# Segment sums of a graph kernel in four 128x32 column tiles, with a block's 28 destination one-hots from one comparison

## The chip, the cores and the metric

The kernel runs on one core of one Trainium2 chip. The metric is the device time of one launch in microseconds (us), median of three runs. Engines are named as in the profile: PE (TensorE matmuls), PEld (TensorE weight loads), DVE (VectorE), ACT (ScalarE), POOL (GpSimd), SP (SyncE, which issues transfers).

## The reference

A graph network over 12,500 nodes with 64 features and 212,500 edges: four residual layers, each followed by a layer norm. In three of them a node gets the sum (or the mean) of the features of its neighbours; the fourth aggregates both ways along the edges. What matters here is this part:

```
segment_sum(x[src], dst, N)        # and with src and dst exchanged
h = relu(mean @ w_l.T + b_l + x @ w_r.T)
x = layernorm(x + layer(x))
```

The third layer runs an MLP on every edge. It has its own pass (`edge_pass`), which the change does not touch.

## The kernel before

**Where the change lies.** After a set-up and a sort of the edges, the program runs five times through `cell_pass` (line 1416): for the layers "mean", "sage1", "sage2", and, behind the edge pass, "bwd" and "both". Each `cell_pass` makes `x[src]` and the sum by destination with matmuls against one-hot matrices.

**The work of a pass.** The nodes are 98 blocks of 128. The edges into one block lie in 25 quads of 128 slots, and a quad has four cells of 32 slots. Values are carried as three bf16 parts side by side (`wide` = 192 columns, 193 with a column of ones in the layers that count, "mean" and "bwd").

- DVE, `sel` (line 1554): for block d it compares 3200 row numbers with the lane, which gives the gather one-hots `hot` (line 1558), and then makes 28 one-hots `pick` of 128x128 for the destinations (line 1562: one for the block's own rows, two for spilled edges, 25 for the quads), each by its own instruction that counts up `pick_ready`. Both buffers are double.
- PE, `gather(m)` (line 1670): a batch of four quads. Each quad is four matmuls with 32 weight columns each, one to each quarter of the partitions of `ps_rows` (line 1679), so 16 per batch.
- ACT, `body` (line 1646): copies a batch from PSUM, as bf16, to `got` (line 1651), and counts up `copied`. `ps_rows` is double, `got` fourfold.
- PE, `segment(m)` (line 1684): per quad one matmul with 128 weight columns, that adds to `ps_sum` of the block (line 1701). At a block's first quad three more come ahead: the own rows (line 1697, from `parts3` at an address from a register) and the spills (line 1699).
- DVE, `finish` (line 1586): folds the three parts of `ps_sum` into one (lines 1594, 1605), in counting layers with four small instructions more (1592 to 1598).
- POOL (line 1527): once per chunk of seven blocks it copies the chunk's rows (line 1538; in "bwd" line 1533).
- `CellWork` (line 1156): per chunk, spread over the next chunk's batches, the node matmuls (lines 1210, 1228, 1235), their copies on ACT (1219) and, where there is a norm, a chain on DVE.

**What sets the order.** All of it is written by hand and bound by semaphores. A block has 6.25 batches, and a loop body holds two chunks: 14 blocks, 88 batches. PE's order is gather(m), segment(m-1), gather(m+1), segment(m). gather(m) waits for copied(m-2), segment(m) for copied(m). DVE's order is sel(d), finish(d-1), node work; sel(d) waits for the gathers and segment sums of block d-2, whose buffers it takes. The first body of a pass is written out, the other six are a loop:

```
def body(i, first=False):
    for m in range(BODY_BATCHES):
        gather(i, m)
        if m > 0 or not first:
            segment(i, m - 1)
        if m >= CHUNK_BATCHES or not first:
            work.tensor(pe, 2 * i + m // CHUNK_BATCHES - 1, m % CHUNK_BATCHES, both_rows, summed)
```

Of the kernel before, what the change touches and what calls it, by code (L numbers as in the profile page):

```python
# [7 lines left out]
ALU = mybir.AluOpType  # L8
# [1142 lines left out]
def column(t, at, n=1):  # L1151

    return t[:, bass.ds(at, n)] if not isinstance(at, int) else t[:, at:at + n]
# [262 lines left out]
def cell_pass(nc, k, table, layer):  # L1416
# [4 lines left out]
    with stage(nc) as (ctx, sem):  # L1421
# [8 lines left out]
            [sem(f"c_low_ready{e}") for e in range(2)])  # L1430
        fetched, cleared, go = sem("c_fetched"), sem("c_cleared"), sem("c_go")
        work = CellWork(nc, k, ctx, sem, layer)
# [6 lines left out]
        def piece(n):  # L1439
            at[0] += n  # L1440
            return words[:, at[0] - n:at[0]]
# [67 lines left out]
        def _(pool):  # L1509
# [17 lines left out]
            def body(i):  # L1527
                for h in range(2):
                    c = 2 * i + h
                    if reverse:  # L1530
                        pool.wait_ge(summed, (c + 1) * CT)
                        pool.sem_inc(go)
                        pool.tensor_copy(t3(column(k.h, c * CW, CW)), mean_rows).then_inc(turned, 1)
                    else:
                        after(pool, work.turned, c * (2 * work.units) - 2 * (work.units - 1))
                        pool.sem_inc(go)
                        own_from = k.h if layer in ("sage2", "both") else k.x
                        pool.tensor_copy(own_rows, t3(column(own_from, c * CW, CW))).then_inc(summed, 1)  # L1538

            body(0)  # L1540
            with pool.Fori(1, NCH // 2) as i:
                body(i)

        @block.vector
        def _(dve):
# [5 lines left out]
            split(dve, 0)  # L1551
            dve.wait_ge(columns_ready, SPILLS)
# [112 lines left out]
        def _(pe):  # L1665
            pe.wait_ge(low_ready[1], (len(own(1)) if fresh else 0) + 1)
            if fresh:
                pe.wait_ge(low_ready[0], len(own(0)))

            def gather(i, m):  # L1670
                n = i * BODY_BATCHES + m
# [12 lines left out]
            def segment(i, m):  # L1684
                n = i * BODY_BATCHES + m
                quads = quads_of(m) if m >= 0 else [(d - PAIR, q) for d, q in quads_of(BODY_BATCHES - 1)]
                pe.wait_ge(copied, n + 1)
                pe.wait_ge(pick_ready, OPS * (i * PAIR + quads[-1][0]) + 1 + SPILLS + quads[-1][1] + 1)
                for s, (d, q) in enumerate(quads):
                    out = ps_sum[d % 2][:, 0:wide]  # L1690
                    if q == 0:
                        after(pe, freed, i * PAIR + d - 1)
                        pe.sem_inc(go)
                        at = i * PAIR + d
                        mine = (k.parts3[:, bass.ds(at, 1), 0:wide].rearrange("p o f -> p (o f)")
                                if not isinstance(at, int) else k.parts3[:, at, 0:wide])
                        pe.matmul(out, pick[d % 2][:, 0, :], mine, start=True, stop=False)
                        for h in range(SPILLS):
                            pe.matmul(out, pick[d % 2][:, 1 + h, :], spill_parts[:, h, 0:wide],  # L1699
                                      start=False, stop=False)  # L1700
# [852 lines left out]
```

## Time and profile before

| | |
|---|---|
| median of 3 runs | 7571.95 us (7569.15 to 7574.66) |
| the profiled execution | 7565.63 us, span 7563.8 us |
| PE busy, share of the span | 5245.1 us, 69%, 75735 matmuls |
| DVE busy | 4931.1 us, 65% |
| ACT busy | 2829.6 us, 37% |
| the five cell passes, from the first gather one-hots | 798, 701, 824, 669 and 733 us, 3725 in all |

In the profile a row of the timeline says when a run of equal instructions starts, how long until its end, the engine, the line, what it writes and reads, how many, and in brackets how long the engine idled before it and what ended that. "issue" is time for which the profile shows no release. A mean in nanoseconds is the duration of one instruction; several can be under way at once. Ends of matmuls are modelled, so starts are the better clock.

### The profile page before, as it was taken

To read this page: it belongs to the slowest core of one execution; us is meant where nothing else is said; L and a number is where in the kernel's file an instruction comes from. 1 tells how busy PE (TensorE), PEld (TensorE's weight loads), DVE (VectorE), ACT (ScalarE), POOL (GpSimd) and SP (SyncE) were. 2 spreads that over 40 slices of the span, in tenths; PEclk is the share of its full clock that TensorE was granted. 3 is DMA by queue.
4 is the path that set the end of the run, shared out by engine and by line. 5 is a ranking of instruction groups with operands and counts; after the bars stand their busy time and mean duration, and the time that the engine had idled before them with its cause. 6 is when DMAs were issued, how large, how long until landed. Compare 5 with 4: busy or idle time off the path is not lost. (4 is left out here: it accounts for less than half of the span.)

```text
span 7563.8 us, 215822 instructions
## 1 busy us (share of the span) xinstructions
PE 5245.1 (69%) x75735; PEld 3593.4 (48%) x75735; DVE 4931.1 (65%) x22363; ACT 2829.6 (37%) x3960; POOL 2960.9 (39%) x3969
## 2 busy tenths in 40 slices
PE   1444444688866999899975655555555679989888
PEld 0222222355533555565644555455555545555555
DVE  4666666888989888887762222222222279989888
ACT  0000000466645776666640000000000057766666
POOL 3999999300001000100007777777777720000000
PEclk8666666799987999899885565665666689999999
DMA  3000000222213333222222222222222223333332
GB/s 45 6 6 6 6 6 6 72 103 100 101 68 104 120 121 121 96 102 97 102 67 52 55 53 55 54 53 54 53 54 54 54 95 120 122 115 118 116 115 96
DMA packets 410225, 556.32 MB, mean 74 GB/s; under 512 B 289377, under 2 KB 292641, under 8 KB 409334
## 3 DMA queue, kind: packets, MB, share of 16 engines
q1 hardware_dynamic: 282692, 475.10, 19.3%
q0 software_dynamic: 53600, 54.86, 3.8%
q10 hardware_dynamic: 73042, 14.13, 0.9%
q8 instruction: 602, 9.86, 0.5%
q14 instruction: 289, 2.37, 0.1%
HBM read 520.42 MB, written 17.33 MB: 71 GB/s over the span
## 5 line engine op out<-in xcount | busy, mean ns | idle before, releaser
L1651 ACT CAST room<-c_ps_rows 128x768 bf16<-128x768 f32 (+1 forms) x3080 | 2462.0, 801 | 1218.2 <-PE c_ps_rows L1679 1112.4
L1562 DVE TENSOR_SCALAR room<-iota,bench 128x128 bf16<-128x128 bf16 x13720 | 2283.9, 248 | 0.2 <-issue 0.2
L1679 PE MATMUL c_ps_rows<-yw_nm,room 128*32 128x192 bf16 (+1 forms) x49000 | 1645.2, 255 | 404.6 <-DVE room L1558 306.3
L1008 POOL DMA_INDIRECT bench<-table_pre,idx x1661 | 1615.7, 973 | 597.4 <-issue 490.9
L1701 PE MATMUL c_ps_sum<-room 128*128 128x192 bf16 (+1 forms) x12250 | 1672.0, 255 | 125.9 <-ACT room L1651 11.4
L1679 PEld LDWEIGHTS c_ps_rows<-yw_nm,room 128*32 128x32 bf16 x49000 | 911.2, 97 | 927.0 <-issue 790.1
L1701 PEld LDWEIGHTS c_ps_sum<-room 128*128 128x128 bf16 x12250 | 917.7, 100 | 711.8 <-DVE room L1562 369.6
L914 DVE TENSOR_TENSOR yw_nm<-ps_attr,bench 128x512 f32<-128x512 f32 x208 | 143.8, 691 | 1481.9 <-DMA bench<-table_pre,idx 1481.9
L906 PE MATMUL ps_attr<-mats,yw_nm 64*128 64x64 f32 x3328 | 407.0, 418 | 907.5 <-DVE yw_nm L914 898.0
L906 PEld LDWEIGHTS ps_attr<-mats,yw_nm 64*128 64x128 f32 x3328 | 374.0, 320 | 970.2 <-issue 970.2
L1072 ACT ACTIVATE yw_nm<-yw_nm 128x512 f32<-128x512 f32 x208 | 131.0, 630 | 1841.4 <-DVE yw_nm L914 1841.4
L442 POOL TENSOR_TENSOR yw_nm<-yw_nm 128x104 bf16<-128x104 bf16 x1900 | 803.3, 459 | 23.5
L640 PE MATMUL s_ps_rank<-yw_nm,upper 128*128 128x416 bf16 x500 | 267.2, 534 | 751.1 <-POOLq L447 747.2
L1105 PE MATMUL ps_seg<-bench,yw_nm 128*64 128x128 f32 x3322 | 723.1, 408 | 0.0
L1105 PEld LDWEIGHTS ps_seg<-bench,yw_nm 128*64 128x64 f32 x3322 | 653.9, 220 | 24.4
L536 DVE SCALAR_TENSOR_TENSOR bench<-yw_nm,s_ps_rank 128x104 bf16<-128x104 bf16 x2000 | 374.6, 258 | 402.8 <-PE s_ps_rank L643 402.8
L1538 POOL COPY room<-h_nm 128x448 f32 (+1 forms) x28 | 16.4, 586 | 1455.8 <-PE n_ps_turn L1210 1455.8
L1538 POOL COPY room<-x_nm 128x448 f32 (+1 forms) x28 | 17.0, 607 | 1401.9 <-PE n_ps_turn L1210 1401.9
L1558 DVE TENSOR_SCALAR room<-room,lane 128x3200 bf16<-128x3200 bf16 x490 | 517.5, 1056 | 29.4 <-PE c_ps_rows L1679 12.5
L640 PEld LDWEIGHTS s_ps_rank<-yw_nm,upper 128*128 128x128 bf16 x500 | 70.0, 140 | 842.0 <-POOLq L447 764.4
L711 ACT CAST small<-s_ps_cells 104x64 bf16<-104x64 f32 x100 | 21.3, 213 | 1175.6 <-PE s_ps_src L664 694.1
L454 POOL TENSOR_TENSOR yw_nm<-yw_nm 128x1280 bf16<-128x1280 bf16 x100 | 330.1, 3301 | 42.2 <-POOL yw_nm L442 32.5
(299 smaller groups left out, 4512.9 us busy)
## 6 DMA issues: line engine op xcount, KB each, us to landing
room<-cell_src_rows SPq DMA_DIRECT2D x392, 800.0 KB, 4.2
room<-cell_dst_rows SPq DMA_DIRECT2D x98, 800.0 KB, 4.2
yw_nm<-in_attr SPq DMA_DIRECT2D x208, 256.0 KB, 2.8
bench<-table_pre,idx POOLq DMA_INDIRECT x1661
yw_nm<-room SPq DMA_DIRECT2D x100, 60.0 KB, 2.3
idx<-in_cols SPq DMA_DIRECT2D x208, 8.0 KB
first<-in_first SPq DMA_DIRECT2D x208, 0.5 KB
table_x<-x_nm SPq DMA_DIRECT2D x14, 224.0 KB, 2.4
```

The costliest lines, as they stand in the source:

```text
L442: last = pool.tensor_tensor(target, sums[b][:, t, :], hot[u][:, t, :], ALU.add)
L454: pool.tensor_tensor(value[b], slot[b].unsqueeze(2).to_broadcast([P, SPAN, 2, CELL]), span[u][:, 1:3, :].rearrange("p f t -> p t f").unsqu ...
L536: last = dve.scalar_tensor_tensor(junk[:, t_, :], hot[u][:, t_, :], 1.0, rank_bank(j)[:, at_:at_ + HOT], ALU.mult, ALU.mult, accum_out=ran ...
L640: pe.matmul(out, k.upper[:, :], hot[u][:, tiles, :], start=True, stop=False)
L906: mm = pe.matmul(ps[:, h * 512 + q * D:h * 512 + (q + 1) * D], attr[h * D:(h + 1) * D, q * P:(q + 1) * P], mat(k, "We_edge", h * D), start ...
L1008: pool.indirect_dma_start(k.gath[b][:, t, 0:D], None, table[0:NP, :], bass.IndirectOffsetOnAxis(ap=k.idx[b][:, t:t + 1], axis=0)).then_inc ...
L1105: mm = pe.matmul(ps_seg[u % 2][0:D, 0:WINDOW], rows[:, halves[t], :], k.oneh[u % 2][:, t, :], start=t == 0, stop=t == tiles_of(j, u) - 1)
L1558: dve.tensor_scalar(hot[b], rows16[b], k.lane1[:, 0:1], None, ALU.is_equal).then_inc(hot_ready, 1)
L1562: dve.tensor_scalar(pick[b][:, q, :], k.iota1[:, :], columns[:, j, q:q + 1], None, ALU.is_equal).then_inc(pick_ready, 1)
L1651: act.copy(got[m % 4][:, 0:BATCH * wide].rearrange("p (a c) -> p a c", a=2), ps_rows[m % 2][:, :].rearrange("p (a c) -> p a c", a=2)[:, :, ...
L1679: mm = pe.matmul(ps_rows[m % 2][c * CELL:(c + 1) * CELL, at:at + wide], hot[d % 2][:, cell * CELL:(cell + 1) * CELL], k.parts3[:, cell, 0: ...
L1701: mm = pe.matmul(out, pick[d % 2][:, 1 + SPILLS + q, :], got[m % 4][:, s * wide:(s + 1) * wide], start=False, stop=q == QUADS - 1)
```

## The change

- The 28 comparisons of a block become one `tensor_tensor` of 128x3584 bf16 elements (line 1582 of the changed kernel): the column numbers of the 28 one-hots, repeated 128 times, against a table `lanes`, which holds each lane number 28 times and is written once per pass (line 1572). `pick` is now laid out (lane, column), so that the 32 weight columns of a matmul lie 28 elements (56 bytes) apart. `columns` becomes bf16. `pick_ready` counts once per block.
- Every matmul of the segment sums becomes four with 32 weight columns, each to its quarter of `ps_sum`: 112 in a block in place of 28. The multiplied rows are the same for the four.
- The block's own rows are no longer read by PE from an address in a register. POOL copies them, 128x193 or 128x192 bf16 per block, to one of two buffers `mine` (line 1538 of the changed kernel), once the segment sums of block d-2 are done, and PE waits for `mine_ready`. POOL's copy of a chunk's rows moves behind the third of these copies (in "bwd" behind the second of the next chunk), and PE's writes to `go` are gone.

```diff
-        pick = [piece(OPS * P).rearrange("p (q n) -> p q n", n=P) for _ in range(2)]
+        pick = [piece(OPS * P).rearrange("p (n q) -> p n q", q=OPS) for _ in range(2)]
...
-        columns = corner(CT * OPS).rearrange("p (t q) -> p t q", q=OPS)
+        columns = corner(CT * OPS // 2).bitcast(BF16).rearrange("p (t q) -> p t q", q=OPS)
+        lanes = corner(OPS * P // 2).bitcast(BF16).rearrange("p (n q) -> p n q", q=OPS)
...
+        mine = [corner(PITCH // 2).bitcast(BF16) for _ in range(2)]
...
                 for h in range(2):
                     c = 2 * i + h
-                    if reverse:
...
+                    for d in range(h * CT, (h + 1) * CT):
+                        n = i * PAIR + d
+                        after(pool, segmented, i * BODY_BATCHES + batch_of(d - 2) + 1)
                         pool.sem_inc(go)
...
+                        pool.tensor_copy(mine[d % 2][:, 0:wide], own_part).then_inc(mine_ready, 1)
+                        if not reverse and d % CT == 2:
+                            rows(c)
+                        if reverse and d % CT == 1 and (h > 0 or not isinstance(i, int)):
+                            rows(c - 1)
...
+            dve.tensor_copy(lanes, k.iota1[:, :].unsqueeze(2).to_broadcast([P, P, OPS])).then_inc(columns_ready, 1)
+            dve.wait_ge(columns_ready, SPILLS + 1)
...
                 after(dve, segmented, i * BODY_BATCHES + batch_of(d - 2) + 1)
                 j = d % CT
-                for q in range(OPS):
-                    dve.tensor_scalar(pick[b][:, q, :], k.iota1[:, :], columns[:, j, q:q + 1], None, ALU.is_equal
-                                      ).then_inc(pick_ready, 1)
+                dve.tensor_tensor(pick[b], columns[:, j, :].unsqueeze(1).to_broadcast([P, P, OPS]), lanes,
+                                  ALU.is_equal).then_inc(pick_ready, 1)
...
+                return pick[d % 2][:, c * CELL:(c + 1) * CELL, q]
...
                 pe.wait_ge(copied, n + 1)
-                pe.wait_ge(pick_ready, OPS * (i * PAIR + quads[-1][0]) + 1 + SPILLS + quads[-1][1] + 1)
+                pe.wait_ge(pick_ready, i * PAIR + quads[-1][0] + 1)
...
                         after(pe, freed, i * PAIR + d - 1)
-                        pe.sem_inc(go)
...
-                        pe.matmul(out, pick[d % 2][:, 0, :], mine, start=True, stop=False)
+                        pe.wait_ge(mine_ready, i * PAIR + d + 1)
+                        for c in range(QUAD):
+                            pe.matmul(out[c * CELL:(c + 1) * CELL, :], hot_of(d, 0, c), mine[d % 2][:, 0:wide],
+                                      start=True, stop=False)
...
-                    mm = pe.matmul(out, pick[d % 2][:, 1 + SPILLS + q, :], got[m % 4][:, s * wide:(s + 1) * wide],
-                                   start=False, stop=q == QUADS - 1)
+                    for c in range(QUAD):
+                        mm = pe.matmul(out[c * CELL:(c + 1) * CELL, :], hot_of(d, 1 + SPILLS + q, c),
+                                       got[m % 4][:, s * wide:(s + 1) * wide], start=False, stop=q == QUADS - 1)
```

PE's order in the loop body of the first pass, two batches with no block's start in them. ISA and REGISTER_ALU are steps of PE's sequencer; `c_copied` is the count of ACT's copies. Before:

```order
L1679 MATMUL c_ps_rows_2162<-yw_nm,room 32x193 [waits c_copied_2130,c_hot_ready_2127]
L1679 MATMUL c_ps_rows_2162<-yw_nm,room 32x193 x15
L1687 REGISTER_ALU
L1688 REGISTER_ALU [waits c_copied_2130]
L1701 MATMUL c_ps_sum_2165<-room 128x193 [waits c_pick_ready_2128]
L1701 MATMUL c_ps_sum_2165<-room 128x193 x3
```

The same batches in the changed kernel:

```order
L1703 MATMUL c_ps_rows_2162<-yw_nm,room 32x193 [waits c_copied_2130,c_hot_ready_2127]
L1703 MATMUL c_ps_rows_2162<-yw_nm,room 32x193 x15
L1711 REGISTER_ALU
L1726 MATMUL c_ps_sum_2165<-room 32x193 [waits c_pick_ready_2128,c_copied_2130]
L1726 MATMUL c_ps_sum_2165<-room 32x193 x15
```

The segment sum's four matmuls are now 16, and the wait for `c_copied` has gone from a step of the sequencer to the first matmul. The start of a block (the own rows, then the spills) in PE's order, before:

```order
L1688 ISA [waits c_copied_2130]
L1701 MATMUL c_ps_sum_2164<-room 128x193 [waits c_pick_ready_2128]
L1697 ISA [waits c_freed_2132]
L1697 MATMUL c_ps_sum_2165<-yw_nm,room 128x193
L1699 MATMUL c_ps_sum_2165<-bench,room 128x193 x2
L1701 MATMUL c_ps_sum_2165<-room 128x193 x3
```

and changed:

```order
L1726 MATMUL c_ps_sum_2164<-room 32x193 [waits c_pick_ready_2128,c_copied_2130]
L1726 MATMUL c_ps_sum_2164<-room 32x193 x3
L1719 MATMUL c_ps_sum_2165<-bench,room 32x193 [waits c_mine_ready_2146,c_freed_2132]
L1719 MATMUL c_ps_sum_2165<-bench,room 32x193 x3
L1723 MATMUL c_ps_sum_2165<-bench,room 32x193 x8
L1726 MATMUL c_ps_sum_2165<-room 32x193 x12
```

Six matmuls are 28 here (4, 4, 8 and 12), and the sequencer's steps between them are gone.

## Rows read from the trace of the kernel before

**Rows 1.** Windows, the five passes: length, busy times (instructions), clock, DMA share, GB/s.

```profile
1410.00:2208.00 798.00, 681.62 (x12808) 428.30 (x12812) 721.13 (x3591) 503.47 (x654) 8.17 (x14) 0.92 0.28 101
2338.00:3039.00 701.00, 650.47 (x12784) 411.27 (x12784) 618.25 (x3106) 497.87 (x639) 8.06 (x14) 0.97 0.34 120
3079.00:3903.00 824.00, 766.89 (x13373) 493.44 (x13373) 676.91 (x3236) 521.37 (x716) 8.28 (x15) 0.93 0.29 102
6123.00:6792.00 669.00, 612.55 (x12481) 377.73 (x12481) 628.02 (x3370) 490.77 (x612) 12.39 (x14) 0.98 0.33 121
6807.00:7540.00 733.00, 656.67 (x12821) 415.80 (x12822) 660.46 (x3209) 500.66 (x655) 8.75 (x16) 0.97 0.34 114
```

**Rows 2.** Groups by line: count | busy us, mean ns of one | idle before, what ended it.

```profile
L1651 ACT CAST room<-c_ps_rows 128x768 bf16<-128x768 f32 (+1 forms) x3080 | 2462.0, 801 | 1218.2 <-PE c_ps_rows L1679 1112.4
L1562 DVE TENSOR_SCALAR room<-iota,bench 128x128 bf16<-128x128 bf16 x13720 | 2283.9, 248 | 0.2 <-issue 0.2
...
L1701 PEld LDWEIGHTS c_ps_sum<-room 128*128 128x128 bf16 x12250 | 917.7, 100 | 711.8 <-DVE room L1562 369.6 <-issue 266.9 <-ACT room L1651 70.0
L1679 PEld LDWEIGHTS c_ps_rows<-yw_nm,room 128*32 128x32 bf16 x49000 | 911.2, 97 | 927.0 <-issue 790.1 <-DVE room L1558 129.0 <-ACT room L1651 0.8
```

**Rows 3.** Timeline in the loop of "sage1": start us, us, engine, line, count [idle before].

```profile
2446.47 1.69 ACT L1651 CAST room<-c_ps_rows 128x768 bf16<-128x768 f32 x2 [2.88 <-PE c_ps_rows L1679]
...
2447.39 0.28 PEld L1701 LDWEIGHTS c_ps_sum<-room 128*128 128x128 bf16 x4 [0.31 <-DVE room L1562]
...
2447.82 0.29 PEld L1679 LDWEIGHTS c_ps_rows<-yw_nm,room 128*32 128x32 bf16 x16 [0.16 <-issue]
...
2448.39 1.70 ACT L1651 CAST room<-c_ps_rows 128x768 bf16<-128x768 f32 x2 [0.24 <-PE c_ps_rows L1679]
```

**Rows 4.** Timeline in the written-out first body of "sage2".

```profile
3087.91 1.69 ACT L1651 CAST room<-c_ps_rows 128x768 bf16<-128x768 f32 x2 [0.29 <-PE c_ps_rows L1679]
...
3088.76 0.28 PEld L1701 LDWEIGHTS c_ps_sum<-room 128*128 128x128 bf16 x4 [0.24 <-ACT room L1651]
```

**Rows 5.** Timeline: the next copy after rows 4, and the first two of the pass.

```profile
3089.76 0.80 ACT L1651 CAST room<-c_ps_rows 128x768 bf16<-128x768 f32 x1 [0.16 <-PE c_ps_rows L1679]
...
3082.27 1.50 ACT L1651 CAST room<-c_ps_rows 128x768 bf16<-128x768 f32 x2 [4.16 <-PE c_ps_rows L1679]
```

**Rows 6.** Timeline in "sage1": a batch of segment sums on PE.

```profile
2448.28 0.51 PE L1701 MATMUL c_ps_sum<-room 128*128 128x192 bf16 x4
```

**Rows 7.** Timeline, "sage1": PE's starts of two blocks, then DVE through one block.

```profile
2620.89 0.25 PE L1697 MATMUL c_ps_sum<-yw_nm,room 128*128 x1
...
2627.12 0.25 PE L1697 MATMUL c_ps_sum<-yw_nm,room 128*128 x1
...
2615.80 1.05 DVE L1558 TENSOR_SCALAR room<-room,lane 128x3200 bf16<-128x3200 bf16 x1
2616.77 4.64 DVE L1562 TENSOR_SCALAR room<-iota,bench 128x128 bf16<-128x128 bf16 x28
...
2622.16 1.05 DVE L1558 TENSOR_SCALAR room<-room,lane 128x3200 bf16<-128x3200 bf16 x1
```

**Rows 8.** Waits: total us, times, longest us.

```profile
PEld c_ps_sum L1701 <- DVE room L1562: 369.6, 1515, 0.6
...
PEld c_ps_rows L1679 <- DVE room L1558: 129.0, 168, 5.5
```

**Rows 9.** Groups: a DVE instruction with two tensor inputs.

```profile
L527 DVE TENSOR_TENSOR yw_nm<-yw_nm,chunk 128x2080 bf16<-128x2080 f32 x100 | 249.1, 2492 | 3.4 <-DMA yw_nm<-room 3.4
```

**Rows 10.** Timeline: PE over the end of a loop body of "sage1".

```profile
2635.64 0.29 PEld L1679 LDWEIGHTS c_ps_rows<-yw_nm,room 128*32 128x32 bf16 x16 [3.42 <-issue]
```

**Rows 11.** DMA queues of one loop body of "sage1", 2512.4 to 2615.7: PE's code queue.

```profile
q8 instruction: 17, 0.28, 1.1%
```

**Rows 12.** Groups by form: weight loads of 104 packed columns; POOL's copy of a chunk's rows.

```profile
L652 PEld LDWEIGHTS s_ps_cells<-yw_nm 128*104 128x104 bf16 x2000 | 132.5, 150 | 51.4 <-POOL yw_nm L454 30.1 <-issue 15.5
...
L1538 POOL COPY room<-x_nm 128x448 f32 x24 | 14.0, 582 | 1289.8 <-PE n_ps_turn L1210 1289.8
```

More of the change, by code:

```diff
@@ L1430, in cell_pass @@
             [sem(f"c_low_ready{e}") for e in range(2)])
-        fetched, cleared, go = sem("c_fetched"), sem("c_cleared"), sem("c_go")
+        fetched, mine_ready, go = sem("c_fetched"), sem("c_mine_ready"), sem("c_go")
         work = CellWork(nc, k, ctx, sem, layer)
@@ L1529, in body, with rows @@
                     c = 2 * i + h
-                    if reverse:
-                        pool.wait_ge(summed, (c + 1) * CT)
+                    for d in range(h * CT, (h + 1) * CT):
+                        n = i * PAIR + d
+                        after(pool, segmented, i * BODY_BATCHES + batch_of(d - 2) + 1)
                         pool.sem_inc(go)
[L1533 to L1538, printed above, removed]
+                        own_part = (k.parts3[:, bass.ds(n, 1), 0:wide].rearrange("p o f -> p (o f)")
+                                    if not isinstance(n, int) else k.parts3[:, n, 0:wide])
+                        pool.tensor_copy(mine[d % 2][:, 0:wide], own_part).then_inc(mine_ready, 1)
[3 more added lines that the diff above has]
+                            rows(c - 1)
+            def rows(c):
+                if reverse:
+                    pool.wait_ge(summed, (c + 1) * CT)
+                    pool.sem_inc(go)
+                    pool.tensor_copy(t3(column(k.h, c * CW, CW)), mean_rows).then_inc(turned, 1)
+                else:
+                    after(pool, work.turned, c * (2 * work.units) - 2 * (work.units - 1))
+                    pool.sem_inc(go)
+                    own_from = k.h if layer in ("sage2", "both") else k.x
+                    pool.tensor_copy(own_rows, t3(column(own_from, c * CW, CW))).then_inc(summed, 1)
+            if fresh:
+                pool.wait_ge(low_ready[0], len(own(0)))
+                pool.wait_ge(low_ready[1], len(own(1)) + 1)
             body(0)
@@ L1542, in _ @@
                 body(i)
+            if reverse:
+                rows(NCH - 1)
         @block.vector
@@ L1668, in _, with hot_of @@
                 pe.wait_ge(low_ready[0], len(own(0)))
+            def hot_of(d, q, c):
+                return pick[d % 2][:, c * CELL:(c + 1) * CELL, q]
             def gather(i, m):
@@ L1692, in segment @@
                         after(pe, freed, i * PAIR + d - 1)
-                        pe.sem_inc(go)
-                        at = i * PAIR + d
-                        mine = (k.parts3[:, bass.ds(at, 1), 0:wide].rearrange("p o f -> p (o f)")
-                                if not isinstance(at, int) else k.parts3[:, at, 0:wide])
-                        pe.matmul(out, pick[d % 2][:, 0, :], mine, start=True, stop=False)
-                        for h in range(SPILLS):
-                            pe.matmul(out, pick[d % 2][:, 1 + h, :], spill_parts[:, h, 0:wide],
-                                      start=False, stop=False)
-                    mm = pe.matmul(out, pick[d % 2][:, 1 + SPILLS + q, :], got[m % 4][:, s * wide:(s + 1) * wide],
-                                   start=False, stop=q == QUADS - 1)
+                        pe.wait_ge(mine_ready, i * PAIR + d + 1)
+                        for c in range(QUAD):
+                            pe.matmul(out[c * CELL:(c + 1) * CELL, :], hot_of(d, 0, c), mine[d % 2][:, 0:wide],
+                                      start=True, stop=False)
+                        for h in range(SPILLS):
+                            for c in range(QUAD):
+                                pe.matmul(out[c * CELL:(c + 1) * CELL, :], hot_of(d, 1 + h, c),
+                                          spill_parts[:, h, 0:wide], start=False, stop=False)
+                    for c in range(QUAD):
+                        mm = pe.matmul(out[c * CELL:(c + 1) * CELL, :], hot_of(d, 1 + SPILLS + q, c),
+                                       got[m % 4][:, s * wide:(s + 1) * wide], start=False, stop=q == QUADS - 1)
                 mm.then_inc(segmented, 1)
```

1 line of the change is left out of this document (removed).

## The prediction

> **What bounds the kernel now.** I read the windows of the five passes first [rows 1]: 3725 of the 7563.8 us of the span. In each, PE and DVE are both busy for 83 to 94% of the time and ACT for 63 to 73%, so a share of busy time does not tell which one sets the pace. The clock is at 0.92 to 0.98 of full speed, and the transfers keep the DMA engines at a third. The change touches nothing outside these passes. There are 5 x 98 = 490 blocks in them.
>
> The timeline of two batches tells it [rows 3]. ACT copies two batches, idles 0.24 us, copies two more; a pair takes 2448.39 - 2446.47 = 1.92 us. It closes a circle through PE:
>
> - the first copy lasts 0.80 us [rows 2] and ends at 2447.27;
> - the segment sum's first weight load starts 0.12 us later, at 2447.39;
> - the next gather's first load starts 0.43 us after that, at 2447.82;
> - the copy of that gather starts 0.57 us later. 0.80 + 0.12 + 0.43 + 0.57 = 1.92.
>
> The reader should see that ACT waits for PE and PE for ACT, since only two batches of `ps_rows` exist. 6.25 batches at 0.96 make 6.0 us, and with a block's own rows and spills PE's block takes 2627.12 - 2620.89 = 6.23 us [rows 7]. DVE's block takes 2622.16 - 2615.80 = 6.36 us there, 4.64 of it the 28 one-hots and 1.05 the gather one-hots [rows 7]. **Two circles of nearly the same length** run side by side, and shortening one alone would give little. This change shortens both.
>
> **The change, part by part.**
>
> *The segment sum's quads.* Four matmuls of a batch start within 0.51 - 0.25 = 0.26 us [rows 6, 7], 0.087 per quad. A gather's batch is four times as many instructions, of 32 columns, and takes 0.28 us between its first and last start as well: 0.29 us for its 16 loads in rows 3. I take a quad of four column tiles at the same 0.087 us, so the 112 matmuls of a block cost what the 28 did.
>
> *The change of tiling.* In the circle, four quads should take 0.35 us, and the gather's load comes after 0.43, behind 0.16 us without a load [rows 3]. Every gather-to-sum border shows that pause, and there the array goes from 32-column tiles to the full width. With one tiling it goes: -0.08 us per pair.
>
> *The wait.* The order shows the wait for `copied` moved from a step of the sequencer to the matmul itself. The written-out first bodies have it there already: copy end 3088.71, load at 3088.76 [rows 4], 0.05 us and not 0.12. The pair takes 3089.76 - 3087.91 = 1.85 us there [rows 4, 5], 0.07 less. I take -0.07.
>
> Together a pair goes from 1.92 to 1.77 us. ACT can follow: with both batches ready it took 1.50 us for two [rows 5]. Per block 3.125 x 0.15 = 0.47 us, PE's block goes to 5.8, and 490 x 0.47 = **-230 us**.
>
> *Own rows and spills.* Three quads more per block, before and after: 0. The register steps that went could give 0.1 us per block, a late `mine` could cost as much: -50 to +50 us, taken at 0. POOL's copy has 193 elements; 448 longer ones took 0.58 us [rows 12]. It is issued when the sums of block d-2 are done and needed 5.8 us later. It lies hidden; what it could collide with is DVE, by at most its own length.
>
> *The one-hots.* One instruction of 3584 elements in place of 4.64 us. With two tensor inputs, one of them four bytes wide, 2080 elements took 2.49 us [rows 9], which makes 4.3 us. The single-input comparison of packed bf16 took 1.05 for 3200 [rows 7], which makes 1.2. The new one is nearest to the latter, but reads two tensors, so I take twice that, 2.4. The Trainium skill ("VectorE: DVE Perf Modes", The perf-mode tier table) has bf16 `tensor_tensor` in SBUF at two elements per cycle, 1.9 us here; the sum would be the same.
>
> DVE's block is then 6.36 - 4.64 + 2.4 = 4.1 us against PE's 5.8. What this gives is what PE loses to DVE today: the sums' loads waited 369.6 us in 1515 pieces for one-hots, the gathers' 129.0 us in 168 [rows 8]. The pause of 0.16 us lies in most of them, so 369.6 - 1515 x 0.16 = 127 and 129.0 - 168 x 0.16 = 102 are DVE's own: 0 to -229 us. A good part of it belongs to the chains of the norms, which run on DVE once per chunk ("mean" took 97 us more than "sage1", whose PE work is the same [rows 1]) and will still hold PE up, by 1.7 us per block less. I take a third, **-75 us**.
>
> *Start of a pass.* `lanes` is 3584 elements on DVE ahead of the first one-hots, where PE waits: 1.2 to 4.3 us by the same rows. And PE's first sum waits for all 28 one-hots, not for one, but the second block's are earlier. I take 2.4 us x 5 = **+12 us** (6 to 30).
>
> *End of a loop body.* PE stands 3.42 us at each [rows 10]. That stays.
>
> Sum: -230 - 75 + 12 = -293 us. The profiled execution took 7565.6 us, 6.3 under the median of the runs shown, so 7272.6 + 6.3, or **7280 us** at the median.
>
> **The rivals.**
>
> *PE starves for code (slower).* PE's code comes by a queue of its own, 17 pieces in 103.3 us [rows 11], one per 6.1 us. A block is now 212 load-and-matmul pairs instead of 128, in 5.8 us, so a piece every 3.5 us. At the end of a loop body, where new code must come before PE goes on, it stood 3.42 us [rows 10]. If a piece is asked for too late, PE stands still for the rest of that time, 1.7 times per block. It decides from (0.47 + 0.15) / 1.7 = 0.37 us per piece (0.15 is the 75 us per block). At 0.6 us: 1.0 per block, 7565.6 + 490 x (1.0 - 0.47) + 12 + 6 = 7840 us. Against it: behind a jump nothing can have been fetched ahead, so that is the worst case.
>
> *Spread weights load slowly.* The 32 weight columns lie 56 bytes apart. No row has such a load; packed ones of 32 and 128 columns mean 97 and 100 ns [rows 2], of 104 columns 150 [rows 12]. Loads hide under the matmuls ahead of them while four take less than 0.087 us. If they set the pace at 0.107 us per quad, the circle gets 0.08 longer per pair and the block's extra quads 0.06: 0.31 us per block, and the time is 7280 + 152 = 7430 us. From 0.125 us per quad the gain is gone; four tiles that take turns would cost hundreds of us more than now. The Trainium skill ("SBUF — State Buffer", Door 1) says that an access which crosses to another 16-byte line each time pays a penalty. By that rule this rival would hold; no row here shows it.
>
> *The one-hots are no faster than 4.3 us.* DVE's block is 6.0 us, it stays the bound in the counting layers and behind every norm, the release is 0 and some 40 us of the rest are lost: 7280 + 75 + 40 = 7395 us.
>
> *The wait gains nothing.* If the first matmul in the loop wakes no sooner than today, 0.07 x 3.125 x 490 = 107 us are missing: 7387 us. The steady loop, not the first body, would show it.
>
> **How the numbers follow.** The forecast has 0.56; slow one-hots 0.09; spread weights 0.12; the wait 0.08; code, or tiles in turn, 0.12; and 0.03 that gains and new waits cancel. A measurement of this kernel can tell about 0.2%, 15 us, from no change. Faster by more: 0.56 + 0.09 + 0.12 + 0.08 = 0.85; the same 0.03; slower 0.12. The forecast's own range is 7195 (half of the remaining 154 us of DVE's bound, and a little for the register steps) to 7350. The upper end goes to 7480 to take in the cases at 7387, 7395 and 7430 with some 50 us for their unknown part. Slower cases stay outside.
>
> **What the profile will show.** Right: a pair of copies in the loop at 1.77 us (1.70 to 1.85); no 0.16 us pause between gathers and sums; the load 0.05 us after the copy's end; the comparison at 1.9 to 2.5 us; DVE idle for a quarter of the passes or more, waiting for PE; passes shorter by 45 to 80 us each, "mean" by most. Wrong: sums' matmuls more than 0.09 us apart per quad; PE idle with "issue" inside loop bodies (code); PE waiting for POOL; loads that last much longer than 97 ns.

## The result, and the profile after

The changed kernel takes **7958.59 us** at the median of four runs (7946.23 to 7966.26), the kernel before in the same comparison 7570.55 (7544.06 to 7574.66). The ratio is 1.0517, with a 95% interval from 1.0502 to 1.0532: **slower by 5.2%, 388 us**. I had forecast 7280. The rival that PE starves for code had a chance of 0.12 with others.

The page of the changed kernel: busy time and instructions of each engine, and the queues of the two engines' code.

```profile
PE 5111.3 (64%) x116895; PEld 4115.1 (52%) x116895; DVE 3677.4 (46%) x9138; ACT 2749.2 (35%) x3960; POOL 3144.0 (40%) x4459
...
q8 instruction: 933, 15.29, 0.8%
q14 instruction: 126, 1.02, 0.0%
```

Before, q8 brought 602 pieces of 9.86 MB in all, for 75735 matmuls and as many loads. There are now 82320 loads and matmuls more and 5.43 MB more, 66 bytes for each: a piece of 16 KB holds about 256 instructions.

The windows of the five passes, from the first gather one-hots to the last (columns as in [rows 1]):

```profile
1411.90:2222.60 810.70, 629.84 (x20751) 512.94 (x20751) 462.66 (x935) 481.79 (x646) 45.27 (x110) 0.93 0.28 101
2364.00:3182.40 818.40, 628.87 (x20743) 517.12 (x20747) 363.01 (x452) 475.84 (x632) 40.45 (x110) 0.92 0.30 104
3232.10:4068.90 836.80, 715.75 (x21358) 577.40 (x21358) 423.55 (x583) 500.44 (x708) 40.53 (x110) 0.92 0.29 101
6301.40:7086.60 785.20, 591.53 (x20452) 492.57 (x20452) 372.93 (x714) 471.98 (x606) 50.13 (x109) 0.92 0.29 104
7110.50:7913.50 803.00, 621.42 (x20731) 508.11 (x20735) 409.19 (x556) 475.72 (x645) 40.48 (x110) 0.93 0.30 105
```

The windows of [rows 1] are some 8 us longer, as they end behind the last one-hots. Between the same two instructions as here, the kernel before took 790, 693, 816, 661 and 724 us. Its "sage1" and "bwd":

```profile
2339.00:3032.00 693.00, 643.86 (x12645) 407.16 (x12649) 611.35 (x3072) 492.31 (x632) 7.53 (x13) 0.97 0.35 121
6124.00:6785.00 661.00, 605.82 (x12339) 373.57 (x12340) 620.37 (x3331) 485.21 (x605) 12.23 (x13) 0.98 0.34 122
```

The reader should see that all five now take about the same time, whatever else they do: those that were short lost most. "sage1" lost 125 us, "bwd" 124, "both" 79, "mean" and "sage2" 21 each, about 370 in all, nearly the whole loss. In "sage1" DVE is busy for 363 us, before 611. PE is busy for less of the time than before, and the granted clock is 0.92 where it was 0.97. An engine that does the same work in more time, less busy and at a lower clock, is waiting. The groups by line, columns as in [rows 2]:

```profile
L1671 ACT CAST room<-c_ps_rows 128x768 bf16<-128x768 f32 (+1 forms) x3080 | 2385.7, 802 | 1681.9 <-PE c_ps_rows L1703 1664.5
L1726 PE MATMUL c_ps_sum<-room 128*32 128x192 bf16 (+1 forms) x49000 | 1934.6, 269 | 412.0 <-ACT room L1671 210.5 <-issue 153.0 <-DVE room L1582 25.7
L1703 PE MATMUL c_ps_rows<-yw_nm,room 128*32 128x192 bf16 (+1 forms) x49000 | 1773.5, 260 | 622.6 <-issue 329.4 <-DVE room L1579 285.2 <-ACT room L1671 6.6
...
L1726 PEld LDWEIGHTS c_ps_sum<-room 128*32 128x32 bf16 x49000 | 1343.7, 144 | 789.1 <-ACT room L1671 553.0 <-issue 197.3
...
L1582 DVE TENSOR_TENSOR room<-bench 128x3584 bf16<-128x3584 bf16 x490 | 992.3, 2025 | 0.0
```

The comparison takes 2.02 us, and PE hardly waits for it (25.7 us). ACT waits 1664.5 us for PE where it waited 1112.4 [rows 2]. What grew most in PE's matmuls is the wait for "issue": 329.4 us ahead of gathers, 153.0 ahead of sums, and 23.5 ahead of the spills. Before, the same waits were 96.0, 5.3 and 0. The sums' waits for ACT's copies grew as well, from 11.4 to 210.5 us, some 0.2 us at a time. They are part of the circle, which between stops is no longer than forecast (below). The timeline shows what such a wait looks like. PE in the loop of "sage1":

```profile
2576.66 0.54 PE L1726 MATMUL c_ps_sum<-room 128*32 128x192 bf16 x16
2577.03 0.51 PE L1703 MATMUL c_ps_rows<-yw_nm,room 128*32 128x192 bf16 x16
2577.74 0.30 PE L1726 MATMUL c_ps_sum<-room 128*32 128x192 bf16 x1 [0.20 <-ACT room L1671]
2580.67 0.54 PE L1726 MATMUL c_ps_sum<-room 128*32 128x192 bf16 x7 [2.63 <-issue]
```

A batch of sums breaks off after its first matmul, with the operands of the other fifteen ready, and goes on 2.9 us later. An earlier stop, also in the middle of a batch, ended at 2574.30. Between the two lie 122 matmuls, 121 or 122 loads and the waits of the sequencer, which make 256 instructions in the trace. From 2557.57, where an earlier stop ends, to 2574.30 there are 1024. **The stops stand where one piece of code ends and the next begins.** All of "sage1" says the same. The changed kernel has 96 gaps of more than 0.6 us between the starts of PE's instructions there (sequencer steps counted), 161 us in all. The kernel before has 7, of 18 us. Of the 95 distances from one gap to the next, 85 are 256 instructions or a multiple of it, to within three.

The DMA view of 2574.3 to 2580.7, in 40 slices of 0.16 us, shows why this one is long:

```profile
DMA  0000995988999998953210014000000000000000
GB/s 0 0 0 0 280 240 120 400 360 360 440 400 440 360 360 320 480 240 120 80 40 40 40 51 102 0 0 0 0 0 0 0 0 0 0 0 0 0 0 0
...
q8 instruction: 1, 0.02, 1.0%
```

From 2574.9 on the rows of a block fill the DMA engines. The one piece of code is the last thing moved (102 GB/s for 0.16 us is 16 KB), at 2578.2, half a microsecond after PE had run out. PE goes on 2.5 us later.

Where no piece is missing, the circle is as short as forecast. ACT's copies and PE's first load of a sum behind one:

```profile
2575.09 1.50 ACT L1671 CAST room<-c_ps_rows 128x768 bf16<-128x768 f32 x2 [1.28 <-PE c_ps_rows L1703]
2576.89 1.50 ACT L1671 CAST room<-c_ps_rows 128x768 bf16<-128x768 f32 x2 [0.30 <-PE c_ps_rows L1703]
```

```profile
2575.94 0.38 PEld L1726 LDWEIGHTS c_ps_sum<-room 128*32 128x32 bf16 x16 [0.46 <-ACT room L1671]
2576.25 0.35 PEld L1703 LDWEIGHTS c_ps_rows<-yw_nm,room 128*32 128x32 bf16 x16
```

A pair takes 1.80 us, the load comes 0.05 us after the copy's end (2575.89), and the pause of 0.16 us at the border is gone.

### The profile page after: what moved, and what is told of

Its sections match the earlier page's. It is cut to its first block and busy times, and to the rows that moved or that the text cites. A ratio compares the mean times of both kernels' runs of the same rounds, so it can differ in the third digit from the quotient of the medians.

```text
span 7944.3 us, 286312 instructions
## 1 busy us (share of the span) xinstructions
PE 5111.3 (64%) x116895; PEld 4115.1 (52%) x116895; DVE 3677.4 (46%) x9138; ACT 2749.2 (35%) x3960; POOL 3144.0 (40%) x4459
## 5 line engine op out<-in xcount | busy, mean ns | idle before, releaser
L1671 ACT CAST room<-c_ps_rows 128x768 bf16<-128x768 f32 (+1 forms) x3080 | 2385.7, 802 | 1681.9 <-PE c_ps_rows L1703 1664.5
L1726 PE MATMUL c_ps_sum<-room 128*32 128x192 bf16 (+1 forms) x49000 | 1934.6, 269 | 412.0 <-ACT room L1671 210.5
L1703 PE MATMUL c_ps_rows<-yw_nm,room 128*32 128x192 bf16 (+1 forms) x49000 | 1773.5, 260 | 622.6 <-issue 329.4
L1726 PEld LDWEIGHTS c_ps_sum<-room 128*32 128x32 bf16 x49000 | 1343.7, 144 | 789.1 <-ACT room L1671 553.0
L1538 POOL COPY bench<-yw_nm 128x192 bf16 (+3 forms) x490 | 181.6, 371 | 3830.4 <-PE c_ps_sum L1726 3827.7
L1703 PEld LDWEIGHTS c_ps_rows<-yw_nm,room 128*32 128x32 bf16 x49000 | 1213.0, 102 | 709.2 <-issue 624.7
L1582 DVE TENSOR_TENSOR room<-bench 128x3584 bf16<-128x3584 bf16 x490 | 992.3, 2025 | 0.0
L442 POOL TENSOR_TENSOR yw_nm<-yw_nm 128x104 bf16<-128x104 bf16 x1900 | 807.1, 456 | 23.5
L1614 DVE TENSOR_REDUCE bench<-c_ps_sum 128x64 f32<-128x192 f32 x490 | 173.0, 353 | 1235.0 <-PE c_ps_sum L1726 1235.0
L1612 DVE COPY bench<-c_ps_sum 128x1 f32<-128x1 f32 x196 | 30.9, 157 | 701.6 <-PE c_ps_sum L1726 701.6
```

Source lines behind the costliest of these rows:

```text
L442: last = pool.tensor_tensor(target, sums[b][:, t, :], hot[u][:, t, :], ALU.add)
L1538: pool.tensor_copy(mine[d % 2][:, 0:wide], own_part).then_inc(mine_ready, 1)
L1582: dve.tensor_tensor(pick[b], columns[:, j, :].unsqueeze(1).to_broadcast([P, P, OPS]), lanes, ALU.is_equal).then_inc(pick_ready, 1)
L1671: act.copy(got[m % 4][:, 0:BATCH * wide].rearrange("p (a c) -> p a c", a=2), ps_rows[m % 2][:, :].rearrange("p (a c) -> p a c", a=2)[:, :, ...
L1703: mm = pe.matmul(ps_rows[m % 2][c * CELL:(c + 1) * CELL, at:at + wide], hot[d % 2][:, cell * CELL:(cell + 1) * CELL], k.parts3[:, cell, 0: ...
L1726: mm = pe.matmul(out[c * CELL:(c + 1) * CELL, :], hot_of(d, 1 + SPILLS + q, c), got[m % 4][:, s * wide:(s + 1) * wide], start=False, stop= ...
```

## The experiments

The theory: **PE's code comes in pieces of 256 instructions, and the change asks for more of them than come.** The rivals: loads from weights 56 bytes apart; the copy of own rows by POOL; the one comparison itself (its 28 one-hots are ready at once or not at all). Times are compared with the kernel before on the same chip. The first four runs take the change apart. The code cuts are shortened to what matters.

**The comparison alone** (`pick_only`), and the rest alone with packed one-hots (`tiles_only`):

```diff
 # pick_only: before, with
-for q in range(OPS):
-    dve.tensor_scalar(pick[b][:, q, :], k.iota1[:, :], columns[:, j, q:q + 1], None, ALU.is_equal)
+dve.tensor_tensor(pick[b], columns[:, j, :].unsqueeze(1).to_broadcast([P, P, OPS]), lanes, ALU.is_equal)
-pe.matmul(ps_sum, pick[d % 2][:, 1 + SPILLS + q, :], ...)
+pe.matmul(ps_sum, pick[d % 2][:, :, 1 + SPILLS + q], ...)
 # tiles_only: after, with the 28 tensor_scalars and
-    return pick[d % 2][:, c * CELL:(c + 1) * CELL, q]
+    return pick[d % 2][:, q, c * CELL:(c + 1) * CELL]
```

> The kernel before with the one comparison of 3584 elements alone; the segment sums keep their 28 full-width matmuls per block, with weights now 56 bytes apart, and own rows are read by PE as before. Code theory (PE stands still because its instructions come 16 KB at a time and the new kernel needs 424 of them per block instead of 256): no more code than before, so no idle time of 1 us and more inside a loop body; DVE's block is 3.9 us instead of 6.4 and gives back some of what PE waited for it, 7500 us (7400 to 7590). Spread-weights theory (loads 56 bytes apart are what costs): 28 slow loads per block at full width, at 0.05 us or more each, 1.4 us per block or 7570 + 690 = 8260 us, at least over 7800.

> The changed kernel with the 28 one-hots made one by one as before and packed, so that no weight load is spread; the segment sums stay in four column tiles and POOL still copies a block's own rows. Code theory: the same 424 PE instructions per block, so the same stalls at every 256th or so instruction, 7900 to 8050 us. Spread-weights theory: the stalls and the loss go, the shorter circle stays, DVE is the bound as before: 7355 us, at most 7570. Theory that the comparison (its longer hold of DVE, its wait for all 28) is the loss: also 7400 to 7570.

`pick_only` took 7564.55 us, ratio 1.0005 [0.9994, 1.0015]: no loss, and no gain. `tiles_only` took 8159.02, 1.079 [1.0772, 1.0808], worse than the whole change. So the loss comes with the tiles, not with the spread weights or the comparison. With four tiles and packed weights PE's sums still wait for "issue" 226.3 us and its gathers 425.2. That it is slower than the whole change I put down to DVE, which has 6.4 us of work per block again and so can't catch up after a stop. No run shows this.

That `pick_only` gains nothing needs a reason too. Its loads in the loop of "sage1":

```profile
2446.22 0.29 PEld L1680 LDWEIGHTS c_ps_rows<-yw_nm,room 128*32 128x32 bf16 x16
2446.69 0.37 PEld L1702 LDWEIGHTS c_ps_sum<-room 128*128 128x128 bf16 x4 [0.18 <-ACT room L1652]
...
2448.12 0.29 PEld L1680 LDWEIGHTS c_ps_rows<-yw_nm,room 128*32 128x32 bf16 x16
```

The copy ahead ended at 2446.64 (it began at 2445.84 with another, 1.74 us for both), so the load wakes 0.05 us behind it, in the steady loop: this gain needs no tiles. But four loads take 0.37 us, where packed ones took 0.28 [rows 3]. The pair is 2448.12 - 2446.22 = 1.90 us, hardly under the 1.92 of before. One gain was eaten by a cost beside it.

**Light row loads**, on the changed kernel and, as a control, on the kernel before:

```diff
-sp.dma_start(rows16[b], row.to_broadcast([P, ROW]))
+sp.dma_start(rows16[b][0:16, :], row.to_broadcast([16, ROW]))   # in the loops
```

In the loops this leaves out 7 of 8 of the rows' bytes, so the sums are not those of the layer. The instructions stay.

> The changed kernel, but the loads of a block's gather rows bring 16 partitions instead of 128 in the loops (the other partitions keep older rows: this leaves out 7 of 8 of the bytes, the instructions stay). If a piece of code comes late because the row transfers stand in its way on the DMA engines, idle time with 'issue' in the five passes falls to a third or less and the time goes to 7300 to 7500 us. If the code's own way (asked for late, 1 us of transfer, some 2.4 us to its first instruction) sets it alone, it stays at 7850 to 7960 us.

> A control for the run with light row loads: the kernel before with the same loads, 16 partitions instead of 128 in the loops (leaves out 7 of 8 of the bytes). If the 258 us that they gave the changed kernel are code that came late behind the rows, the kernel before, which needs a piece only every 6.1 us, gains little: 7480 to 7570 us. If light rows help whatever the code (other waits, SBUF, the clock), it gains about as much: 7300 us.

The changed kernel took 7700.5 us, 1.0191 [1.0172, 1.0209]. Against 1.0517 that is 0.0326, or 247 us of the loss. The kernel before took 7552.31, 0.998 [0.997, 0.999], and gained 15. So about 230 us of the loss are code that comes late behind the rows, and neither of my two cases for `light_rows` was right by itself: the stops became shorter, but stayed. Three in a row on PE:

```profile
2702.91 0.43 PE L1703 MATMUL c_ps_rows<-yw_nm,room 128*32 128x192 bf16 x11 [0.42 <-issue]
...
2707.13 0.55 PE L1726 MATMUL c_ps_sum<-room 128*32 128x192 bf16 x14 [0.80 <-issue]
...
2711.21 0.56 PE L1726 MATMUL c_ps_sum<-room 128*32 128x192 bf16 x16 [0.79 <-ACT room L1671]
...
2715.17 0.51 PE L1703 MATMUL c_ps_rows<-yw_nm,room 128*32 128x192 bf16 x14 [0.62 <-issue]
```

These lie 4.22, 4.08 and 3.96 us apart, with 256 instructions in each stretch. (The third is put down to ACT, whose copy ended at 2710.65, half a microsecond before; it stands at the end of a piece like the others.) The DMA view from 2707.1 to 2711.1, in slices of 0.1 us:

```profile
GB/s 0 0 0 0 0 0 0 0 0 0 0 0 0 0 164 0 0 0 0 0 0 0 448 384 128 0 0 64 0 0 0 0 0 0 0 0 0 0 82 0
```

The piece moves at 2708.5, 1.4 us after PE has begun the piece before it, and nothing else moves just before it. PE runs it 2.7 us after that. So **even with free DMA engines a piece costs some 4.0 us from one start to the next.** A body of 14 blocks had 17 pieces [rows 11], 1.21 per block; the change adds (933 - 602) / 490 = 0.68. 1.89 x 4.0 = 7.6 us per block, node work and body ends included. The kernel before took 693 / 98 = 7.1 us for that in "sage1" and 661 / 98 = 6.7 in "bwd".

With light rows these passes come down to that limit. Here are the windows of "sage1" and "bwd", and the code that came in each:

```profile
2329.30:3088.90 759.60, 613.16 (x20751) 498.67 (x20751) 362.90 (x453) 475.22 (x632) 40.69 (x110) 0.95 0.11 32
q8 instruction: 181, 2.97, 1.7%
6171.00:6873.00 702.00, 566.43 (x20452) 462.19 (x20452) 372.73 (x713) 470.12 (x606) 49.58 (x109) 0.97 0.10 30
q8 instruction: 175, 2.87, 1.7%
```

That is 4.20 us per piece in "sage1" and 4.01 in "bwd". With full rows the same passes take 4.5 us per piece.

**Fewer instructions: two tiles of 64 columns** in place of four of 32, with the spread weights (`two_tiles`) and with packed ones made one by one (`two_packed`):

```diff
-for c in range(QUAD):
-    pe.matmul(out[c * CELL:(c + 1) * CELL, :], hot_of(d, q, c), ...)
+for c in range(2):
+    pe.matmul(out[c * 64:(c + 1) * 64, :], hot_of(d, q, c), ...)   # 64 columns each
```

> The changed kernel with its segment sums in two tiles of 64 columns instead of four of 32: 312 PE instructions per block instead of 424 (256 before). Code theory, with a piece of 256 to be had every 4.1 us at best, as the changed kernel's stalls show: 312 need 5.0 us, less than the 6 of a block, so most stalls go: 7400 to 7600 us. If tiled sums cost something by their number or the tiling itself (each of 84 more matmul pairs its share of 388 us), 28 of the 84 are left: 7562 + 130 = 7690 us.

> The run with packed one-hots made one by one and POOL's copies again, but in two tiles of 64 columns: 312 PE instructions per block where the same with four tiles had 424 and 8159 us. In the run with two tiles and spread weights the stalls at multiples of 256 instructions were gone, but 64 spread columns took 216 ns to load and a batch of sums 0.57 us, which made 8027 us; packed, that cost should go too. Code theory: no such stalls, 7560 to 7680 us. If tiled sums cost by their number: 7562 + 597 / 3 = 7760 us or more.

`two_tiles` took 8027.04 us, 1.0606 [1.0584, 1.0628], and `two_packed` 7760.55, 1.0243 [1.0215, 1.0271]. Both missed my numbers for the code theory, so the place of the time must decide. In `two_tiles` the matmuls' waits for "issue" are back at the level of before (103.0 and 10.7 us): the starving is gone, and another cost has its place, loads of 64 spread columns. (At this pace a piece is needed less often, too: "sage1" takes 791 us for 134 of them, 5.9 us each.) The groups of sums' loads, of `two_tiles` and then of `two_packed`:

```profile
L1726 PEld LDWEIGHTS c_ps_sum<-room 128*64 128x64 bf16 x24500 | 1804.1, 216 | 511.8 <-ACT room L1671 336.4 <-issue 174.7
```

```profile
L1725 PEld LDWEIGHTS c_ps_sum<-room 128*64 128x64 bf16 x24500 | 1032.8, 113 | 741.4 <-DVE room L1581 364.1 <-issue 308.0 <-ACT room L1670 66.5
```

216 ns against 113. A batch of sums takes 0.57 us to load there, and a copy comes every 1.11 us, not 0.96. So the first run was confounded, and doesn't speak against the number of tiles. In `two_packed` PE waits 172.5 and 50.6 us for "issue", between before (101 in all) and after (506): at (712 - 602) / 490 + 1.21 = 1.44 pieces per block of 6.2 us the code is needed every 4.3 us, just above 4.0, and rows in its way still make it late. Its 7760 is what I had put down for a cost that goes by the number of tiles, and the waits that fall from 652 us in `tiles_only` to 223 while 84 extra matmul pairs become 28 fit both readings. The place of the stops speaks for code. "sage1" is 60 us longer than before (753 against 693). It has 39 gaps of more than 0.6 us, 68 us in all, against 7 of 18 us, and 27 of the 38 distances between them are multiples of 256 instructions. A cost that goes by the number of tiles would not stand there.

**Four tiles, weights close together** (`tiles_group`: the changed kernel with its comparison laid out in pairs, as `group_2` below):

> The changed kernel whole, four tiles and 424 instructions per block, but its comparison laid out in pairs of one-hots, weights 4 bytes apart instead of 56. Code theory: the spread loads are not what holds it, the pieces are, so it stays far above the kernel before: 7850 to 7960 us. If the spread loads had a part in the loss beside the code, as they had 70 us at full width, it comes to 7850 or less; if they alone were it, below 7562.

7947.1 us, 1.0502 [1.0478, 1.0526], against 1.0517 for the change. The sums' loads fell from 144 to 102 ns and the time stayed: in the changed kernel the spread weights cost nothing. All its "issue" waits are there (352.0 and 173.8 us).

**POOL's copy alone** (`mine_only`: before, with the copy and `mine` as the matmul's operand, full width):

> The kernel before with POOL's copy of a block's own rows alone: 28 packed one-hots one by one, full width, PE without its register steps. I had that part at 0 with -50 to +50 us: 7512 to 7612. If POOL's copy or the wait for it is part of the changed kernel's loss, it is slower than 7612, and PE waits for POOL by name.

7591.99 us, 1.0036 [1.0023, 1.0048]. It costs 27 us, and PE's matmuls wait for POOL 3.1 us. So the range held, and the copy can be a small part of the 388 at most.

**Padding PE's code.** Two tries to add instructions without work told little:

```diff
 for s, (d, q) in enumerate(quads):
+    for _ in range(7):
+        pe.sem_inc(go)     # pad_7; pe.nop() in pad_nop
```

> The kernel before with seven semaphore steps of PE's sequencer ahead of each of the 25 sums' quads of a block: 175 instructions more per block, 431 with the others, next to the changed kernel's 424; no work for the array. Code theory: PE stalls for 1 us and more at every 256th instruction or so, inside batches, where the kernel before has none, and the time is 7850 to 8150 us. [...]

> The same padding as with the semaphore steps (which turned out to wait for the array, about 0.13 us each), with seven empty instructions of PE's sequencer in their place: 431 instructions per block as the changed kernel has 424, and none for the array. Code theory: a piece every 4.1 us or later makes 431 / 256 x 4.1 = 6.9 us per block at least, with stalls at multiples of 256 instructions: 7850 to 8050 us. Without a limit by code: 7562 us plus what the steps themselves take where nothing hides them.

`pad_7` took 19153.11 us, 2.5339 [2.5296, 2.5381]. Its sums' matmuls start 1.05 us apart:

```profile
2500.06 0.32 PE L1703 MATMUL c_ps_sum<-room 128*128 128x193 bf16 x1 [0.80 <-issue]
2501.11 0.32 PE L1703 MATMUL c_ps_sum<-room 128*128 128x193 bf16 x1 [0.73 <-issue]
```

The seven semaphore steps start 0.15 us apart, 1.05 us for the seven, and they do so also long after the matmul ahead has ended. (The expectation of `pad_nop` says that they wait for the array. That reading was wrong.) A block takes some 31 us, 24 more than before, and its 1.9 pieces are needed every 16 us, far above 4.0. The run could not show a stop for code. In `pad_nop` the empty instructions were left out when the program was built (q8 has its 602 pieces), so it is the kernel before once more: 7568.14 us, 1.0001 [0.9991, 1.0011]. It shows only how well two equal kernels agree.

**One comparison, weights packed or nearly.** If `pick_only` lost its gain to the loads, another layout should give it back. `packed_one` is laid out (one-hot, column); `group_4` and `group_2` in groups of G one-hots, so that one matmul's weights lie 8 or 4 bytes apart:

```diff
-pick = [piece(OPS * P).rearrange("p (n q) -> p n q", q=OPS) for _ in range(2)]
+pick = [piece(OPS * P).rearrange("p (g n q) -> p g n q", n=P, q=G) for _ in range(2)]
-dve.tensor_tensor(pick[b], columns[:, j, :].unsqueeze(1).to_broadcast([P, P, OPS]), lanes, ALU.is_equal)
+dve.tensor_tensor(pick[b], columns[:, j, :].rearrange("p (g q) -> p g q", q=G).unsqueeze(2)
+                  .to_broadcast([P, OPS // G, P, G]),
+                  lanes.unsqueeze(1).to_broadcast([P, OPS // G, P, G]), ALU.is_equal)
```

> The kernel before with one comparison per block, but laid out (column, lane), so that the weights of each of the 28 full-width matmuls lie packed; the operand that is broadcast has stride 0 innermost then. In the run with the other layout the load woke 0.05 us after the copy, not 0.12, but four loads took 0.37 us and not 0.28, and the pair stayed at 1.91. If that is where the gain went, the pair is 1.85 us here, 3.125 x 0.07 x 490 = 107 us: 7450 us (7400 to 7500), as long as the comparison takes under 3.5 us. If the release of DVE and the wake are worth nothing in themselves, 7560. The comparison itself: 2.0 us if the broadcast costs nothing, 3.8 if it halves the rate.

> The kernel before with one comparison per block, laid out in groups of four one-hots: (group, column, four), so that a matmul's weights lie 8 bytes apart instead of 56, and both inputs of the comparison still run over neighbouring elements innermost. If the comparison stays at 2.0 us and four loads fall from 0.37 us to near 0.28, the gain that the spread loads ate appears: the kernel with 56 bytes made 7565, and 0.07 x 3.125 x 490 = 107 us come off: 7460 us (7420 to 7530). If the loads stay at 150 ns: 7565. If runs of four slow the comparison to 3.9 us: 7700 or more.

> As the last, in groups of two: weights 4 bytes apart. If the pitch sets the load, 128 columns take 100 to 110 ns here, and the time is the one with groups of four or below it, 7460 us (7420 to 7530), unless runs of two elements slow the comparison.

`packed_one` took 7775.05 us, 1.0271 [1.0253, 1.0289]. Its comparison is the slow form, and PE's matmuls wait 205.0 us for it:

```profile
L1563 DVE TENSOR_TENSOR room<-bench 128x3584 bf16<-128x3584 bf16 x490 | 1905.0, 3888 | 0.0
```

`group_4` took 7510.42 us, 0.992 [0.9899, 0.994], and **`group_2` 7495.64, 0.9912 [0.9895, 0.9928]: faster than both kernels.** Its comparison and its sums' loads:

```profile
L1563 DVE TENSOR_TENSOR room<-bench 128x3584 bf16<-128x3584 bf16 x490 | 991.2, 2023 | 0.0
L1703 PEld LDWEIGHTS c_ps_sum<-room 128*128 128x128 bf16 x12250 | 920.9, 100 | 644.2 <-ACT room L1653 490.6 <-issue 148.5
```

Two neighbours are enough for the 2.02 us, and the loads are at 100 ns like packed ones. The gathers' loads in "sage1":

```profile
2446.26 0.29 PEld L1681 LDWEIGHTS c_ps_rows<-yw_nm,room 128*32 128x32 bf16 x16 [0.16 <-issue]
...
2448.12 0.29 PEld L1681 LDWEIGHTS c_ps_rows<-yw_nm,room 128*32 128x32 bf16 x16 [0.16 <-issue]
```

This pair takes 1.86 us, as expected.

## Why the prediction was wrong, point by point

**The step that failed** is "a quad of four column tiles at the same 0.087 us, so the 112 matmuls of a block cost what the 28 did". Their starts do lie that close (16 sums within 0.33 us), but the 84 extra pairs cost code. PE's matmuls waited 506 us for "issue" where they had waited 101. I had seen the pieces, had worked out that one would be needed every 3.5 us, and had named the rival with the place where it would show. What I had wrong was its weight, in two ways. I counted 1.7 pieces per block from the loads and matmuls of gathers and sums alone; with node work and sequencer steps there are 1.89, one every 3.1 us of the 5.8 forecast. And I took the 3.42 us at a loop's end for the worst case, which a steady flow would not meet. The runs show a limit of the steady flow, about 4.0 us per piece with free DMA engines and more behind rows, and the need lies under it. The rows before held a warning. If a piece that is asked for at a jump comes after 3.42 us, a need every 3.5 us, let alone 3.1, leaves nothing to spare.

How the 388 us divide, as far as the runs show. Light rows took some 230 us of the time away that the kernel before did not gain, and "issue" fell from 506 to 319 us with them. The other part is the limit of 4.0 us itself, and a lower clock behind stops. The windows of the changed kernel behind the stop of 3.51 us that ends at 2557.57, and behind the one of 0.76 us that ends at 2574.30:

```profile
2557.60:2560.00 2.40, 2.40 (x64) 2.40 (x67) 0.00 (x0) 1.27 (x2) 0.00 (x0) 0.50 0.70 271
2574.30:2577.70 3.40, 3.00 (x121) 2.51 (x120) 1.22 (x1) 2.31 (x4) 0.00 (x0) 1.00 0.67 239
```

The granted clock is 0.50 behind the long one, the lower of the engine's two levels (1.2 GHz), and batches of 16 start 0.64 us apart there. ACT's copies come every 1.28 us until 2563.37. Behind the short one it is 1.00 (2.4 GHz), the batches start 0.33 apart, and a copy comes every 0.90 us. How much this adds in all, apart from the stops, wasn't measured.

**The pair.** The size was right. Wake 0.05 us, no pause, 1.80 us against 1.77 forecast, between stops. But those 230 us were never to be had, since PE was held by its code.

**The wait.** Right in mechanism (0.05 us in the steady loop in `pick_only` as well). It came with the one comparison, however, not with the tiles.

**Own rows and spills.** 0 with 50 on either side; POOL's copy alone costs 27 us at full width.

**The one-hots.** 2.02 us; I took 2.4. My estimate from two elements per cycle, by the Trainium skill ("VectorE: DVE Perf Modes", The perf-mode tier table), was 1.9 us, and the trace agrees within 0.13. It held with runs of 28, 4 and 2 elements innermost. With stride 0 there the comparison took 3.89 us (`packed_one`).

**Start of a pass.** Right. The table takes 2.0 us of DVE, and the first sum starts 3.55 us behind the first one-hots where it was 3.46: 2.1 us x 5 = 11, forecast 12.

**DVE's release.** I took 75 us. `pick_only` had it whole, with the start of a pass and slower loads against it, and gained 0; `group_2` gained 67 to 72 us by all means together, less than the pair of 1.86 would give on every block (3.125 x 0.06 x 490 = 92). So the release was worth little, as far as these runs tell: where DVE no longer held PE, ACT's copies did. In `group_2` the sums' loads wait 490.6 us for ACT, where before they waited 70.0, and 369.6 for DVE [rows 2].

**Spread weights.** The rival was real at full width, though not where I had it. 128 columns took 150 ns at 56 bytes, 118 at 8 and 100 at 4; 32 columns 144 and 102; 64 columns 216 and 113. It ate `pick_only`'s gain and cost nothing in the changed kernel. By the Trainium skill ("SBUF — State Buffer", Door 1) each access that crosses to a new 16-byte line pays a penalty, and at least two hits per line are needed for full bandwidth. The 150 ns at 56 bytes agree. The 118 ns at 8 bytes, two columns in a line, do not quite: 100 would be full speed.

**One-hots too slow, wait for nothing.** Neither came.

## What to carry to other kernels

Count instructions as a resource: tiling a matmul multiplies its loads and matmuls while the array's time stays, and a hand-written loop too long to be kept is fetched anew each time. Divide the span by the pieces on the engine's code queue; where the need comes near 4 us per 16 KB, with bulk transfers beside it, look for stops at every 256th instruction before you write the tiles. And take a change apart: here its better half, one comparison per block, gained 0.9% (`group_2`) once its layout suited the loads that read it.

## What the runs showed of the hardware

**Code in pieces.** PE stopped at multiples of 256 instructions, and a piece took about 4.0 us from one start to the next. In "sage1" of the changed kernel the first instruction behind a gap came 2.4 us (median) after the start of the piece's transfer, mostly 2.2 to 3.0. The Trainium skill ("Advanced Engine Details and Errata", ISA Cache) has a line of 16 KB, 256 instructions, which agrees. By the same section TensorE's cache holds 128 KB. The passes' body of 14 blocks is 17 pieces, 272 KB, and is fetched every time. The loops of the sort, before the passes, are not. In this window of the kernel before there are 7130 loads and matmuls, and the DMA view of the same stretch has no q8 row:

```profile
210.00:1370.00 1160.00, 542.43 (x3565) 298.75 (x3565) 755.75 (x4212) 50.39 (x214) 1093.43 (x1946) 0.66 0.05 6
```

So a body of few enough blocks might need no code at all in the loop. It wasn't tried: buffers and loops go by fourteen blocks here, and half of 272 KB would still be a little over 128.

**Loads of 64 spread columns are slower than of 128**, 216 ns against 150 at the same 56 bytes. The Trainium skill ("TensorE: Matmul & The Clock Gate", Weight-path perf modes — Fast Weight Load (FWL) and DoubleRow) has the fast load for exactly 128 weights. The spread loads of these two widths agree; packed, the difference is small (113 and 100 ns).

**A semaphore step of PE is dear.** Seven of them ahead of each matmul took the starts from 0.087 to 1.05 us apart. The steps start 0.15 us apart (`pad_7`), while the matmul ahead of them lasts 0.32 us, so most of them have no matmul to wait for.
